# Raw weight pieces in a ring of 4608 columns instead of four places of 768

## The chip, the cores and the metric

The kernel runs on all 8 cores of one Trainium2 chip. Each core computes one half (128 tokens) of one of the four sequences of the batch, all cores run the same program on their own data, and nothing is exchanged between them. The metric is the device time of the slowest core in microseconds (us). The runs before the change took 271.46, 269.56 and 269.09 us, with a median of 269.56 us.

## The reference

A macaron block on x of shape (4, 256, 256):

```
x = x + 0.5 * ffn(layernorm(x))
x = x + gla(layernorm(x))
x = x + 0.5 * ffn(layernorm(x))      # the same weights as in the first ffn
```

`ffn` is itself a transformer layer: an RMS norm, causal softmax attention with 16 heads of width 128 (`wq`, `wk`, `wv` are 256 x 2048, `wo` is 2048 x 256), then a second RMS norm and a mixture of experts. Its gate takes a softmax over 16 experts, keeps the best 6 and renormalises. Each expert is `silu(t @ gate.T) * (t @ up.T) @ down.T` with an inner width of 176, and a shared expert of width 352 is added. `gla` is a linear attention: with `phi(x) = elu(x) + 1` on q and k it takes running sums of `k * v` and of `k` over the sequence, forms `q * kv_sum / (q * k_sum + eps)`, and projects. Everything is float32.

## The kernel before

**Stages.** A core walks through attention 0, experts 0, the linear attention, attention 1 and experts 1. In stage 0 it treats both tiles of 128 tokens of its sequence (the earlier one is needed as keys), in the last stages only its own.

**Two halves of every weight.** A float32 product on TensorE is made of fp32r passes: an operand is split into a high part (the value rounded to fp32r) and a low part (the rest). So each weight piece is transferred as raw float32 into the SBUF tensor `raw`, then copied with rounding into its high place (`ring_h`, `kept_h` and others), then `raw - high` is written to the low place. Who rounds is fixed by the set `POOL_ROUNDS`: GpSimd (POOL) at L418, or ScalarE (ACT) at L477 in `round_weights`. The subtraction at L423 is always POOL's and ends with an increment of `weight_ready`. TensorE (PE) waits for `weight_ready` in `weights` before it uses a piece.

**The list of pieces.** `ORDER` holds 104 pieces in one fixed order, numbered from 0. An attention piece is 512 columns wide (256 KB): "qk" is one head of wq and wk, "wv" and "wo" cover two heads. A piece of the experts has 512 to 768 columns. In attention 0, nine expert pieces of up to 768 columns are mixed in (`EARLY_STEPS`), which is why POOL has more to do there. Positions that matter below: 9 is the first expert piece (704 columns, rounded by POOL), 10 is "qk" of head 5, 12 is "qk" of head 6, 18 is "qk" of head 8 and 19 is "wv" of heads 8 and 9. Pieces 10, 12, 18 and 19 are rounded by ACT.

**Staging before.** `raw` has `RAW` = 4 places of `SLOT` = 768 columns, and piece n goes into place n % 4, whatever its width. SyncE (SP) issues all 104 transfers in order, and ahead of transfer n it waits until `weight_ready` has reached n - 3, that is until POOL has done with piece n - 4. `ld_raw[n % 4]` counts what has landed.

**Order on ACT.** ACT runs its instructions strictly in the written order. In attention step j it takes the high part of the transposed probabilities (L516), the exponentials of head j (L507), the high part of the next q and k (L498), the high part of the context (L522), then rounds the first weight piece of the step (L477), takes the high part of v (L490), and rounds the second piece. If a piece has not landed, all that is written behind its rounding stands still.

**Order on the vector engine (DVE).** In step j: the masked maximum (L735), the low part of the probabilities (L760), normalising (L747, L752), the low parts of q and k (L717), of the context (L767, L770) and of v (L706). In steps 2 and 3 of attention 0 it also writes the residual of one tile each (`residual`, L684), from SBUF to SBUF. PE's step begins with the transposes of the probabilities (L1167), goes on with scores, q and k, the context, v, and ends with the output projection.

**The start.** ACT's own queue loads the second tile of x, `ident`, `lnw`, `mask` and `sums`; SP's queue loads the first tile of x and then the weight pieces. ACT waits for `ident` and `lnw` before its first activation (L485), and PE runs 15 matmuls on zeros (`keep_warm`, L1095) until then.

Lines that the change touches: L70 (`RING, RAW`), L174 (`raw`), L267 (`raw_place`), L272 (`ld_raw`), L394 to L404 (SP's waits and transfers), L416 (POOL's wait) and L475 (ACT's wait).

Of the kernel before, what the change touches and what calls it, by code (L numbers as in the profile page):

```python
# [65 lines left out]
PIECE = 2 * D  # L66
UP_WIDTHS = [WIDTHS[0] + E] + WIDTHS[1:]
MOE_COLS = [(DC * WIDTHS[g], DC * UP_WIDTHS[g], len(blocks_at(g)) * D) for g in range(G)]
SLOT = max(max(cols) for cols in MOE_COLS)
RING, RAW = 8, 4  # L70
ROLLED = (6, 7, 8)
KEPT = [g for g in range(G) if g not in ROLLED]
KEPT_AT = {g: sum(sum(MOE_COLS[h]) for h in KEPT if h < g) for g in KEPT}
# [80 lines left out]
ROLL_ORDER = [(g, part) for g in ROLLED for part in range(3)]  # L154


def program(nc, x_in, att_in, gu_in, dn_in, ln_in, ident_in, mask_in, sums_in, out):
    ctx = ExitStack()
    with ctx:
# [11 lines left out]
            return both, both[:, 0:cols], both[:, cols:2 * cols]  # L171

        hT_both, hTh, hTl = hl("hT", DC * S)
        raw = sb("raw", RAW * SLOT)  # L174
        ring_h, ring_l = sb("ring_h", RING * PIECE, F32R), sb("ring_l", RING * PIECE, F32R)
        kept_h = sb("kept_h", KEPT_COLS, F32R)
        kept_l = sb("kept_l", KEPT_COLS, F32R)
# [86 lines left out]
            return {"att": att_place, "moe": moe_place, "gla": gla_place}[piece[0]](*piece[1:])  # L264

        def raw_place(n):
            a = SLOT * (n % RAW)  # L267
            return raw[:, a:a + place(ORDER[n])[0].shape[1]]


        ld_x, ld_first, ld_const = [sem(f"ld_x{t}") for t in range(TILES)], sem("ld_first"), sem("ld_const")
        ld_raw = [sem(f"ld_raw{s}") for s in range(RAW)]  # L272
        stored = sem("stored")
        pool_rounded, act_rounded = sem("pool_rounded"), sem("act_rounded")
        weight_ready = sem("weight_ready")
# [114 lines left out]
        @block.sync  # L390
        def _(sp):
            sp.dma_start(cols(X, 0), x_in[:, 0, :]).then_inc(ld_x[0], 16)
            for n, piece in enumerate(ORDER):
                if n >= RAW:  # L394
                    sp.wait_ge(weight_ready, n - RAW + 1)
                if piece[0] == "att":
                    source = att_in[ATT_ORDER.index(piece[2:])]
                elif piece[0] == "gla":
                    source = att_in[ATT_PIECES + GLA_ORDER.index(piece[1])]
                elif piece[3] == 2:  # L400
                    source = dn_in[piece[2]][:, 0:MOE_COLS[piece[2]][2]]
                else:
                    source = gu_in[2 * piece[2] + piece[3]][:, 0:MOE_COLS[piece[2]][piece[3]]]
                sp.dma_start(raw_place(n), source).then_inc(ld_raw[n % RAW], 16)  # L404
            sp.wait_ge(x_moe, TILES + 1)
            sp.dma_start(out, cols(X, OWN)).then_inc(stored, 16)
            sp.wait_ge(stored, 16)
# [3 lines left out]
        def _(pool):  # L411
            def split(n):
                piece = ORDER[n]
                hi, lo = place(piece)
                if piece in POOL_ROUNDS:
                    pool.wait_ge(ld_raw[n % RAW], 16 * (n // RAW + 1))  # L416
                    wait_for_place(pool, piece)
                    nc.gpsimd.tensor_scalar(hi, raw_place(n), 1.0, 1.0, ALU.mult, ALU.mult)\  # L418
                        .then_inc(pool_rounded, 1)
                    pool.wait_ge(pool_rounded, rounded_before(n + 1, True))  # L420
                else:
                    pool.wait_ge(act_rounded, rounded_before(n + 1, False))
                nc.gpsimd.tensor_tensor(lo, raw_place(n), hi.bitcast(F32), ALU.subtract)\  # L423
                    .then_inc(weight_ready, 1)
# [34 lines left out]
        def _(act):  # L459
# [10 lines left out]
            def round_weights(part, L, step, these=slice(None)):  # L470

                for piece in SCHEDULE.get((part, L, step), ())[these]:
                    if piece not in POOL_ROUNDS:
                        n = POSITION[piece]
                        act.wait_ge(ld_raw[n % RAW], 16 * (n // RAW + 1))  # L475
                        wait_for_place(act, piece)
                        nc.scalar.activation(place(piece)[0], raw_place(n), ACT.Copy).then_inc(act_rounded, 1)  # L477

# [985 lines left out]
```

## Time and profile before

| what | value |
|---|---|
| median of 3 runs | 269.56 us |
| the profiled execution | 269.18 us |
| its span, slowest core (4) | 267.4 us |
| spans of cores 0 to 7 | 267.1, 264.4, 265.8, 264.2, 267.4, 264.1, 266.0, 265.3 us |
| mean granted TensorE clock of cores 0 to 7 | 0.994, 1.000, 1.000, 1.000, 0.998, 1.000, 1.000, 1.000 |
| PE busy | 253.3 us (95%) |
| DVE busy | 199.2 us (74%) |
| POOL busy | 170.9 us (64%) |
| ACT busy | 157.9 us (59%) |
| packets of SP's queue (q1) | 31.41 MB, 40.5% of 16 DMA engines |

The span runs from the first to the last instruction of a core; the execution's time has 1.8 us around it. Matmuls are pipelined and their ends modelled, so that PE's 95% doesn't mean that PE was never short of work. In the page's 40 slices of 6.7 us, POOL stands at 9 tenths in nearly all of slices 3 to 9 and 17, and falls to 0 in the linear attention. The stages on core 4: attention 0 from about 10 to 90 us, experts 0 to about 155, linear attention to about 176, attention 1 to 233, experts 1 to the end.

### The profile page before, as it was taken

How to read it: one execution, taken by the hardware profiler on the slowest of the kernel's cores; microseconds unless marked ns; L12 is line 12 of the kernel's file. 1: busy time of each engine (PE TensorE's matmuls, PEld its weight loads, DVE VectorE, ACT ScalarE, POOL GpSimd, SP SyncE). 2: the span in 40 equal slices, each digit the busy share in tenths (PEclk: the TensorE clock that was granted, in tenths of full speed). 3: DMA queues.
4: the chain of work that ended last, by engine and by line, in shares of the span. 5: the costliest groups of instructions: out<-in, count | busy, mean ns of one | idle time of the engine just before them, and what ended most of it. 6: DMA issues, size and time to landing. Idle time of an engine off the chain costs nothing.

```text
span 267.4 us, 5569 instructions; the slowest of 8 cores (264.1 to 267.4 us)
## 1 busy us (share of the span) xinstructions
PE 253.3 (95%) x1847; PEld 230.7 (86%) x1847; DVE 199.2 (74%) x704; ACT 157.9 (59%) x405; POOL 170.9 (64%) x142
## 2 busy tenths in 40 slices
PE   8799898999998989999999998989999999999995
PEld 2589897999997679899999875578999999599995
DVE  4478886878787599555478988668888888578553
ACT  1677686687856476766446723136777776265551
POOL 1749797999975069989524835020999997067550
PEclk9999999999999999999999999999999999999999
DMA  6646565566573235665522340001345457125100
GB/s 136 197 119 156 154 148 168 152 158 197 160 225 100 59 105 138 192 197 162 153 81 78 105 136 0 0 6 36 119 139 167 162 150 211 46 66 173 58 0 20
DMA packets 16011, 32.29 MB, mean 121 GB/s; under 512 B 1904, under 2 KB 2672, under 8 KB 15984
## 3 DMA queue, kind: packets, MB, share of 16 engines
q1 hardware_dynamic: 15264, 31.41, 40.5%
q10 hardware_dynamic: 720, 0.53, 0.8%
q8 instruction: 15, 0.25, 0.4%
q14 instruction: 12, 0.10, 0.1%
HBM read 31.80 MB, written 0.13 MB: 119 GB/s over the span
## 4 chain that ended last, share of the span: by engine, by line
PE 48%; DVE 25%; ACT 9%; DMA 7%; POOL 7%; issue 3%; ACTq 0%; DVEq 0%
PE bank L1055 32%; ACT bank L507 4%; POOL ring_l L423 4%; PE bank L1200 3%; DMA raw<-att_dram 3%; DVE QK L717 3%; DVE work L752 3%; PE bank L1156 3%; DVE bank L735 2%; PE bank L1263 2%; DMA lnw<-ln_dram 2%; PE bank L1095 2%; DVE Vl L706 2%; DMA raw<-dn_dram 2%; DVE Cl L770 2%
## 5 line engine op out<-in xcount | busy, mean ns | idle before, releaser
L423 POOL TENSOR_TENSOR ring_l<-raw,ring_h 128x512 fp32r<-128x512 f32 (+1 forms) x82 | 115.1, 1417 | 58.2 <-ACT ring_h L477 56.6
L477 ACT ACTIVATE ring_h<-raw 128x512 fp32r<-128x512 f32 (+1 forms) x67 | 45.1, 690 | 4.0 <-DMA raw<-att_dram 3.9
L1055 PE MATMUL bank<-ring_h,hT 128*128 128x256 f32 (+1 forms) x200 | 35.9, 301 | 0.0
L507 ACT ACTIVATE bank<-bank,nmax 128x256 f32<-128x256 f32 (+1 forms) x48 | 19.7, 410 | 24.5 <-DVE nmax L735 24.5
L826 DVE SCALAR_TENSOR_TENSOR work<-work,bank 128x192 f32<-128x192 f32 (+2 forms) x54 | 15.7, 332 | 20.7 <-ACT work L562 20.6
L423 POOL TENSOR_TENSOR kept_l<-raw,kept_h 128x768 fp32r<-128x768 f32 (+3 forms) x18 | 29.7, 1663 | 0.8
L1055 PEld LDWEIGHTS bank<-ring_h,hT 128*128 128x128 f32 x200 | 30.2, 189 | 0.0
L1055 PE MATMUL bank<-hT,ring_h 128*128 128x256 f32 x192 | 28.4, 283 | 0.0
L1055 PE MATMUL bank<-kept_h,hT 128*128 128x384 f32 (+3 forms) x144 | 28.2, 317 | 0.0
L1095 PE MATMUL bank<-zeros 128*128 128x512 bf16 x85 | 24.7, 422 | 1.2 <-DVE zeros L959 1.2
L1055 PEld LDWEIGHTS bank<-hT,ring_h 128*128 128x128 f32 x192 | 25.2, 190 | 0.2 <-DVE hT L698 0.2
L1156 PE MATMUL bank<-QK 128*128 128x128 f32 (+1 forms) x144 | 24.9, 297 | 0.2 <-DVE QK L725 0.2
L1055 PEld LDWEIGHTS bank<-kept_h,hT 128*128 128x128 f32 x144 | 23.5, 188 | 0.0
L1055 PE MATMUL bank<-ring_l,hT 128*128 128x256 f32 (+1 forms) x100 | 22.2, 303 | 0.9 <-DVE Vl L706 0.9
L717 DVE TENSOR_TENSOR QK<-bank,QK 128x512 fp32r<-128x512 f32 (+2 forms) x48 | 20.8, 460 | 2.0 <-ACT QK L498 2.0
L569 ACT ACTIVATE PT<-bank 128x384 fp32r<-128x384 f32 (+1 forms) x27 | 12.6, 466 | 14.8 <-PE bank L1263 14.6
L562 ACT ACTIVATE work<-bank,half_rstd 128x384 f32<-128x384 f32 (+2 forms) x27 | 14.8, 551 | 10.9 <-PE bank L1055 9.8
L752 DVE TENSOR_SCALAR work<-bank,rinv 128x256 f32<-128x256 f32 (+1 forms) x48 | 19.6, 437 | 1.1
L418 POOL TENSOR_SCALAR ring_h<-raw 128x512 fp32r<-128x512 f32 x15 | 9.4, 624 | 16.8 <-PE bank L1055 11.2
L735 DVE CUSTOM_DVE_ANT_0 bank<-bank,mask 128x256 f32<-128x256 f32 (+1 forms) x48 | 17.7, 396 | 2.9 <-PE bank L1156 2.7
L498 ACT ACTIVATE QK<-bank 128x512 fp32r<-128x512 f32 (+1 forms) x32 | 17.4, 544 | 3.8 <-PE bank L1055 3.8
L1156 PEld LDWEIGHTS bank<-QK 128*128 128x128 f32 x144 | 19.1, 190 | 0.6 <-DVE QK L725 0.4
(161 smaller groups left out, 616.2 us busy)
## 6 DMA issues: line engine op xcount, KB each, us to landing
raw<-att_dram SPq DMA_DIRECT2D x68, 256.0 KB, 2.9
raw<-gu_dram SPq DMA_DIRECT2D x18, 384.0 KB, 3.2
raw<-dn_dram SPq DMA_DIRECT2D x10, 384.0 KB, 3.4
raw<-gu_dram SPq DMA_DIRECT2D x4, 256.0 KB, 2.8
raw<-dn_dram SPq DMA_DIRECT2D x2, 256.0 KB, 2.9
raw<-gu_dram SPq DMA_DIRECT2D x1, 368.0 KB, 4.2
raw<-gu_dram SPq DMA_DIRECT2D x1, 352.0 KB, 2.8
mask<-mask_dram ACTq DMA_DIRECT2D x1, 192.0 KB, 6.9
```

The lines of the kernel that those rows point to most:

```text
L423: nc.gpsimd.tensor_tensor(lo, raw_place(n), hi.bitcast(F32), ALU.subtract)\
L477: nc.scalar.activation(place(piece)[0], raw_place(n), ACT.Copy).then_inc(act_rounded, 1)
L498: nc.scalar.activation(QKh[:, 512 * (g % 2):512 * (g % 2) + qkn], qk_bank(g)[:, 0:qkn], ACT.Copy).then_inc(qk_hi, 1)
L507: last = nc.scalar.activation(score_bank(g)[:, a:b], score_bank(g)[:, a:b], ACT.Exp, bias=nmax[:, q:q + 1], scale=-1.0, accum_out=rsum[:, ...
L562: nc.scalar.activation(tanh_t[u % 2][:, 0:width(u)], gate_bank(u), ACT.Tanh, scale=half_rstd[:, t:t + 1])\
L717: return v.tensor_tensor(QKl[:, a + o:a + o + n], qk_bank(g)[:, o:o + n], QKh[:, a + o:a + o + n].bitcast(F32), ALU.subtract)
L735: return v.tensor_tensor_reduce(out=score_bank(g)[:, a:b], in0=score_bank(g)[:, a:b], in1=added[:, a:b], scale=-SCALE, scalar=3.0e38, op0= ...
L752: last = v.tensor_scalar(probs[g % 2][:, a:b], score_bank(g)[:, a:b], rinv[:, q:q + 1], None, ALU.mult)
L826: made = [wrote(v.scalar_tensor_tensor(tanh_t[u % 2][:, o], tanh_t[u % 2][:, o], 1.0, gate_bank(u)[:, o], ALU.add, ALU.mult)) for o in halves]
L1055: last = nc.tensor.matmul(o, a, b, start=start and n == 0, stop=stop and n == len(hi + lo) - 1, skip_group_check=not (start and stop))
L1095: nc.tensor.matmul(idle[:, :], zeros[:, 0:P], zeros[:, :], start=True, stop=True)
L1156: last = nc.tensor.matmul(score_bank(g)[:, a:a + keys], part(qk, P * m, P)[q], part(qk, qn, keys)[k], start=n == 0, stop=q == 1, skip_grou ...
```

## The change

`raw` grows from 4 x 768 = 3072 to 4608 columns and is used as a ring in which pieces lie end to end: a piece takes just its own width, and one that doesn't fit before the end goes to column 0. For each piece `FREED_BY` names the last piece whose columns it overwrites, and not less than n - 10, since `ld_raw` now has 10 semaphores (`LANDINGS`). SP's transfer n waits until `weight_ready` has reached `FREED_BY[n] + 1`. No instruction of ACT, POOL, DVE or PE is added, dropped or moved; the order of the transfers is the same.

```
-RING, RAW = 8, 4
+RING, STAGING, LANDINGS = 8, 4608, 10
...
+def piece_cols(piece):
+    return MOE_COLS[piece[2]][piece[3]] if piece[0] == "moe" else PIECE
+
+def staging_places():
+    at, freed_by, head = [], [], 0
+    for n, piece in enumerate(ORDER):
+        end = head + piece_cols(piece)
+        if end > STAGING:
+            head, end = 0, piece_cols(piece)
+        before = [m for m in range(n) if at[m] < end and at[m] + piece_cols(ORDER[m]) > head]
+        at.append(head)
+        freed_by.append(max([n - LANDINGS] + before))
+        head = end
+    return at, freed_by
...
-        raw = sb("raw", RAW * SLOT)
+        raw = sb("raw", STAGING)
...
-            a = SLOT * (n % RAW)
-            return raw[:, a:a + place(ORDER[n])[0].shape[1]]
+            return raw[:, STAGED_AT[n]:STAGED_AT[n] + piece_cols(ORDER[n])]
...
-                if n >= RAW:
-                    sp.wait_ge(weight_ready, n - RAW + 1)
+                after(sp, weight_ready, FREED_BY[n] + 1)
...
-                    pool.wait_ge(ld_raw[n % RAW], 16 * (n // RAW + 1))
+                    landed(pool, n)
```

By this rule pieces 0 to 8 wait for nothing, piece 9 (the first to wrap) waits for piece 1, piece 10 for piece 2, piece 19 for piece 12, and in general an attention piece waits for the one 7 to 9 before it, an expert piece mostly for the one 5 to 7 before it.

## Rows read from the trace of the kernel before

**Rows 1.** Spans of all cores: length, mean granted TensorE clock.

```profile
core 0: 267.1 us, clock 0.994
```

**Rows 2.** Waits of ACT on core 4: us in total, times, longest us.

```profile
ACT ring_h L477 <- DMA raw<-att_dram: 3.9, 5, 2.6
ACT kept_h L477 <- DMA raw<-dn_dram: 2.5, 1, 2.5
```

**Rows 3.** ACT's waits for attention pieces on core 0.

```profile
ACT ring_h L477 <- DMA raw<-att_dram: 2.5, 4, 1.1
```

**Rows 4.** PE in time, core 4, attention 0, transposes only: start us, us, what.

```profile
25.74 0.49 PE L1167 MATMUL bank<-ident,work 128*128 128x128 f32 x3
31.44 0.49 PE L1167 MATMUL bank<-ident,work 128*128 128x128 f32 x3
36.05 0.49 PE L1167 MATMUL bank<-ident,work 128*128 128x128 f32 x3
40.52 0.49 PE L1167 MATMUL bank<-ident,work 128*128 128x128 f32 x3
46.68 0.49 PE L1167 MATMUL bank<-ident,work 128*128 128x128 f32 x3
```

**Rows 5.** ACT in time, core 4; brackets: idle before, and its releaser.

```profile
25.58 0.63 ACT L477 ACTIVATE ring_h<-raw 128x512 fp32r<-128x512 f32 x1 [0.59 <-DMA raw<-att_dram]
...
43.14 0.63 ACT L477 ACTIVATE ring_h<-raw 128x512 fp32r<-128x512 f32 x1 [2.60 <-DMA raw<-att_dram]
```

**Rows 6.** Chain of waits, core 4: start us, us, what.

```profile
1.64 6.46 DMA lnw<-ln_dram
...
21.89 3.66 DMA raw<-att_dram
...
38.00 5.12 DMA raw<-att_dram
```

**Rows 7.** DVE in time, core 4, steps 2 and 3 of attention 0.

```profile
26.16 0.29 DVE L770 TENSOR_TENSOR Cl<-bank,Cl 128x128 fp32r<-128x128 f32 x1
26.52 0.42 DVE L706 TENSOR_TENSOR Vl<-bank,Vh 128x256 fp32r<-128x256 f32 x1
26.86 1.46 DVE L684 TENSOR_SCALAR Y<-X,mv,scales 128x256 f32<-128x256 f32 x1
...
31.98 0.29 DVE L770 TENSOR_TENSOR Cl<-bank,Cl 128x128 fp32r<-128x128 f32 x1
32.19 0.41 DVE L706 TENSOR_TENSOR Vl<-bank,Vh 128x256 fp32r<-128x256 f32 x1
32.52 0.40 DVE L684 TENSOR_SCALAR Y<-X,mv,scales 128x256 f32<-128x256 f32 x1
```

**Rows 8.** POOL in time, core 4, the same stretch.

```profile
25.20 1.71 POOL L423 TENSOR_TENSOR kept_l<-raw,kept_h 128x704 fp32r<-128x704 f32 x1
26.87 2.58 POOL L423 TENSOR_TENSOR ring_l<-raw,ring_h 128x512 fp32r<-128x512 f32 x2
31.40 2.68 POOL L423 TENSOR_TENSOR ring_l<-raw,ring_h 128x512 fp32r<-128x512 f32 x2 [1.96 <-ACT ring_h L477]
```

**Rows 9.** DVE in time, core 0, step 2.

```profile
27.66 0.29 DVE L770 TENSOR_TENSOR Cl<-bank,Cl 128x128 fp32r<-128x128 f32 x1
...
28.53 1.31 DVE L684 TENSOR_SCALAR Y<-X,mv,scales 128x256 f32<-128x256 f32 x1
```

**Rows 10.** POOL in time, core 0, the same stretch.

```profile
28.39 2.57 POOL L423 TENSOR_TENSOR ring_l<-raw,ring_h 128x512 fp32r<-128x512 f32 x2
```

**Rows 11.** PE in time, core 0, its first transposes of probabilities.

```profile
20.20 0.55 PE L1167 MATMUL bank<-ident,work 128*128 128x128 f32 x3 [0.41 <-DVE work L752]
```

**Rows 12.** The same on core 2.

```profile
18.85 0.55 PE L1167 MATMUL bank<-ident,work 128*128 128x128 f32 x3 [0.42 <-DVE work L752]
```

**Rows 13.** Stretches of core 0: length, busy us per engine, granted clock, DMA share, GB/s.

```profile
5.00:10.00 5.00, 2.55 (x11) 1.17 (x10) 1.82 (x12) 1.19 (x3) 3.47 (x4) 0.92 0.89 257
10.00:15.00 5.00, 5.00 (x29) 3.72 (x28) 3.16 (x19) 2.97 (x8) 3.20 (x4) 0.74 0.40 121
```

More of the change, by code:

```diff
@@ L154 @@
 ROLL_ORDER = [(g, part) for g in ROLLED for part in range(3)]
+def piece_cols(piece):
[11 more added lines that the diff above has]
+    return at, freed_by
+STAGED_AT, FREED_BY = staging_places()
 def program(nc, x_in, att_in, gu_in, dn_in, ln_in, ident_in, mask_in, sums_in, out):
@@ L266, in raw_place, with landed @@
         def raw_place(n):
-            a = SLOT * (n % RAW)
-            return raw[:, a:a + place(ORDER[n])[0].shape[1]]
+            return raw[:, STAGED_AT[n]:STAGED_AT[n] + piece_cols(ORDER[n])]
+        def landed(eng, n):
+            eng.wait_ge(ld_raw[n % LANDINGS], 16 * (n // LANDINGS + 1))
         ld_x, ld_first, ld_const = [sem(f"ld_x{t}") for t in range(TILES)], sem("ld_first"), sem("ld_const")
-        ld_raw = [sem(f"ld_raw{s}") for s in range(RAW)]
+        ld_raw = [sem(f"ld_raw{s}") for s in range(LANDINGS)]
         stored = sem("stored")
@@ L403, in _ @@
                     source = gu_in[2 * piece[2] + piece[3]][:, 0:MOE_COLS[piece[2]][piece[3]]]
-                sp.dma_start(raw_place(n), source).then_inc(ld_raw[n % RAW], 16)
+                sp.dma_start(raw_place(n), source).then_inc(ld_raw[n % LANDINGS], 16)
             sp.wait_ge(x_moe, TILES + 1)
@@ L474, in round_weights @@
                         n = POSITION[piece]
-                        act.wait_ge(ld_raw[n % RAW], 16 * (n // RAW + 1))
+                        landed(act, n)
                         wait_for_place(act, piece)
```

## The prediction

> **What bounds the kernel now.** I read the views in this order: spans of all cores, ACT's waits, PE in time, then ACT, DVE and POOL in time around the places where PE lost something, and the start of the slowest cores.
>
> The time is that of the slowest core, and the cores run one program, so what matters is which delays all of them share and which one had by chance. Core 4 ended last in the profiled execution, core 0 only 0.3 us before it [rows 1]. That execution took 269.18 us for a span of 267.4, so I add 1.8 us to a span. It stands 0.4 us under the median of the runs, 269.56.
>
> A change of staging can only save time in which an engine stood still for a raw piece. The reader is to see in ACT's waits on core 4 that attention pieces cost five waits and 3.9 us, 2.6 of it in one, and expert pieces one long wait of 2.5 us [rows 2]. Core 0 has 2.5 us in four waits, the longest 1.1 [rows 3]. These are upper bounds, since PE need not feel a wait of ACT. Attention 1 and experts 1 show next to nothing of the kind: there the pieces land over a microsecond before ACT reaches them.
>
> What PE felt is seen in the transposes that open each attention step. The undisturbed step takes 40.52 - 36.05 = 4.47 us. Two steps stick out on core 4: 25.74 to 31.44, 5.70 us, 1.23 too long; and 40.52 to 46.68, 6.16 us, 1.69 too long. The step at 31.44 takes 4.61, 0.14 too long [rows 4]. From step 46.68 on they keep to 4.47. So the whole of attention 0 has 3.1 us to give, on this core.
>
> **The second loss (piece 19).** ACT stood 2.60 us until 43.14 [rows 5]. The transfer was issued at 38.00 and took 5.12 us [rows 6], longer than the others by chance. It could not be issued before, as it waited for POOL to finish piece 15. In the ring it waits for piece 12, which is the first of the two products that POOL began at 31.40; half of 2.68 puts its end at 32.7 [rows 8]. Issued then, with the same flight of 5.12, it lands at 37.9, while ACT wants it at 43.14 - 2.60 = 40.54. The wait is gone with 2.7 us to spare: core 4 gains 1.7 us. A wait of 2.60 cost PE 1.69, so 0.9 of such a wait is hidden; core 0's longest, 1.1 [rows 3], costs 0.2 by that measure, and this is core 0's gain here.
>
> **The first loss (piece 10).** ACT stood 0.59 us until 25.58 for it [rows 5]; it was issued at 21.89 [rows 6], when POOL had finished piece 6. In the ring it waits for piece 2, long done by then, so it will lie there many microseconds early. But 0.59 us on ACT isn't 1.23 on PE, so the rest has another source, and DVE shows it. The residual of tile 0 took 1.46 us from 26.86, the same instruction one step later 0.40 us from 32.52 [rows 7]. On POOL, a product began at 26.87 and the pair ended at 29.45 (26.87 + 2.58), so the first of them ended near 28.2; the residual ended at 28.32 [rows 7, 8]. In the later step the residual began at 32.52, while POOL's first product (31.40 and half of 2.68) ran to about 32.7, and it was through at 32.92, with that pair of products 0.1 us longer than the other pair. So the residual gets by at the boundary between two POOL instructions: asked for 0.2 us ahead of it, it slips in; asked for just after, it stands until the next one. Core 0 repeats the miss: asked for at 28.53, product begun at 28.39, 1.31 us [rows 9, 10].
>
> The Trainium skill, "SBUF — State Buffer", Who interferes with whom, has the one shared port pair of VectorE and GpSimd as an exclusive lock, held for a whole instruction by whichever starts first. The two residuals agree (1.46 and 0.40 us). The rule would allow a loss of a whole product as well as a gain, so it is behind one of the rivals.
>
> Now what the change does to this. DVE goes from the context's low part to v's low part in 0.21 us and on to the residual in 0.33 when nothing holds it (31.98, 32.19, 32.52). In the late step the first gap was 0.36, as v's high part stood behind the late rounding on ACT [rows 7]. Without the wait the residual is asked for at 26.16 + 0.54 = 26.70, 0.17 us ahead of POOL's boundary at 26.87, and on core 0 at 27.66 + 0.54 = 28.20, 0.19 ahead of 28.39 [rows 7 to 10]. POOL itself doesn't move: its product of piece 9 (25.20 + 1.71) is bound by what is ahead of it on POOL [rows 8]. The gain is bounded by 0 (the residual still misses, ends at the same time, and nothing moves) and by 1.23. With the residual through at about 27.1 instead of 28.3 the masked maximum behind it starts 1.2 us sooner; 0.14 us, what the second residual costs a step that catches the boundary, stays. I take 1.1 us, on every core.
>
> **Experts.** The one long wait of core 4, 2.5 us [rows 2], lengthens a single unit of work by a few tenths at most, as the units of the experts are bound by PE and ACT is ahead of it. I take 0.4 for core 4 and nothing for core 0; the bounds are 0 and, for core 4, the whole 2.5.
>
> **What costs nothing.** Semaphores: ten instead of four, but no instruction more on any engine. SP's waits come earlier; behind them on SP stand only further transfers and the store at the end. ACT, POOL and DVE keep their order, so a wait taken away moves nothing past anything. Deeper transfers move the same 31.41 MB. The price is 0 as long as flights keep their length; if more were in the air and flights doubled from core 4's 3.66 us [rows 6], pieces would still be early by the added lead of three or more pieces, at 1.3 us of POOL each.
>
> **The start.** Here the change acts visibly: nine weight transfers instead of four are issued at once. Core 0's first step of transposes begins at 20.20 us, core 2's at 18.85 [rows 11, 12], and core 0 has a granted clock of 0.92 and 0.74 in the two stretches around 10 us [rows 13], 1.2 GHz for a part of them, after PE had stood waiting for the first activations (busy 2.55 of 5 us). What PE waits for is `lnw`, 6.46 us in flight on core 4 [rows 6], beside four weight pieces of 1 MB. If the engines share by turns between ACT's queue and SP's, five more pieces behind the four change nothing before 10 us: 0. The other bound is that `lnw` waits for all of them: 5 x 256 KB at 257 GB/s [rows 13] are 5.1 us. I take 0: `lnw` landed at 8.1 us, when even four pieces weren't through at that rate with the rest (1.7 MB need 6.5 us from about 2 us on), so ACT's queue wasn't served behind SP's.
>
> **Sum.** Core 0: 267.1 - 1.1 - 0.2 = 265.8. Core 4: 267.4 - 1.1 - 1.7 - 0.4 = 264.2. The slowest is now core 0, by its start, and the profiled execution would take 265.8 + 1.8 = 267.6 us. As the median of the runs stands a bit higher, I say 267.7, 0.7% under 269.56.
>
> **Rivals.**
> - *No core starts late.* Core 0's clock at the start is luck. With core 2's start the slowest is at 265.8 - 1.35 = 264.5, that is 266.3 us. For it: seven cores of eight had no such dip. Against: three runs before it lie at 269.1 and more, so late starters or late pieces are there in each. Chance 0.25.
> - *The residual still misses POOL's boundary.* The margin is 0.17 us. Then the first loss stays whole: 267.1 - 0.2 = 266.9, that is 268.7 us. For it: core 0's residual missed by 0.14 us only, so tenths decide. Chance 0.15. By the skill's lock a miss costs a whole product again, which is this case.
> - *A wait for POOL takes the place.* PE gets ahead by 1.3 to 2.8 us in attention 0 while POOL keeps its own pace there, so PE may wait for `weight_ready` and give all back, or the ring doesn't bring transfers forward as it says: 269.2 to 269.6. Against it: PE names POOL as the end of no wait in attention 0 today. Chance 0.11.
> - *Slower: the start.* The five further pieces go ahead of `lnw`, `ident` and `mask` on the 16 DMA engines. If they are shared half and half, the first step begins 2.6 us later, 270.3 us; if `lnw` comes last, 5.1 later, 272.8. It decides from the point at which `lnw` lands beyond 8.5 us. For it: the engines are 0.89 busy in that stretch [rows 13]. Chance 0.06.
>
> On the last: the Trainium skill, "DMA: Bandwidth & Descriptors", Issuing engines are not separate DMA queues, says that transfers from all issuers run on the same 16 engines and interleave, which speaks against the change at the start; the same page's Queues, rings and completion order has each engine take turns between queues by packets, by which the extra cost is 0. `lnw` in flight for 6.46 us beside 1 MB fits both; no row of this trace tells them apart.
>
> **How the numbers follow.** Forecast 267.7 us, chance 0.43, its own range 266.9 to 268.4. A measurement of this kernel can tell about 1% from no change, 2.7 us, so faster means under 266.9. That takes the case of good starts (0.25) and a small tail of the forecast (0.03): 0.28. Slower than 272.3 is only the upper part of the start's case, with a little for what I don't see: 0.04. The rest is 0.68. The range 8 in 10 runs from 266.0, under the case of good starts, to 269.3, over the missed boundary and half of the case without gain.
>
> **What would show it.** In the profile after: no wait of ACT for a raw piece over 0.2 us in attention 0 and experts 0 (step 1); the residual of tile 0 through in 0.4 to 0.6 us on most cores, and no attention step of 5.7 us (step 2); the first transposes of every core at 20.2 us or before, with `lnw` landing by 8.5 (step 3); steps of 4.47 us to the end of attention 0, attention 1 and experts 1 unchanged to 0.1 us; no wait of PE for POOL (step 4). The prediction is wrong if the 5.7 us steps stay although the pieces lie there, or if the start of all cores moves.

## The result and the profile after

The changed kernel takes 268.68 us (median of 10 runs) where the kernel before, run beside it, takes 271.28: ratio 0.9925, 95% interval 0.9901 to 0.9949. Some runs of any kernel here are slower as a whole, with one die of four cores at a lowered clock (292.5 us once for the changed kernel), and these are left out of every ratio, though not of the two medians just given. Its profiled execution took 267.91 us for a span of 266.1, again 1.8 us beside the span; the forecast for that sum was 267.6. The kernel before had medians between 269.1 and 271.3 us from one set of runs to the next, so below each kernel is given as its ratio to the kernel before on the same chip, with the 95% interval (in brackets).

The spans of all cores, with the mean granted TensorE clock:

```profile
core 0: 263.2 us, clock 1.000
core 1: 264.1 us, clock 0.999
core 2: 265.2 us, clock 0.993
core 3: 263.8 us, clock 0.999
core 4: 264.0 us, clock 1.000
core 5: 263.3 us, clock 1.000
core 6: 266.1 us, clock 0.994
core 7: 263.3 us, clock 1.000
```

The cores now lie within 3 us, and the two longest are the two with a lowered clock [before: rows 1]. What the change did is seen best on core 4, which ended last before. PE in time, transposes only, columns as in [rows 4]:

```profile
25.64 0.49 PE L1190 MATMUL bank<-ident,work 128*128 128x128 f32 x3
30.13 0.49 PE L1190 MATMUL bank<-ident,work 128*128 128x128 f32 x3
34.75 0.49 PE L1190 MATMUL bank<-ident,work 128*128 128x128 f32 x3
39.21 0.49 PE L1190 MATMUL bank<-ident,work 128*128 128x128 f32 x3
43.69 0.49 PE L1190 MATMUL bank<-ident,work 128*128 128x128 f32 x3
```

The step that took 5.70 takes 4.49 (30.13 - 25.64), the one that took 6.16 takes 4.48 (43.69 - 39.21), and the one of 4.61 is still there (34.75 - 30.13 = 4.62). DVE and then POOL on the same core, the rows that answer to [rows 7, 8]:

```profile
26.06 0.29 DVE L793 TENSOR_TENSOR Cl<-bank,Cl 128x128 fp32r<-128x128 f32 x1
26.27 0.41 DVE L729 TENSOR_TENSOR Vl<-bank,Vh 128x256 fp32r<-128x256 f32 x1
26.60 0.41 DVE L707 TENSOR_SCALAR Y<-X,mv,scales 128x256 f32<-128x256 f32 x1
```

```profile
25.10 1.70 POOL L446 TENSOR_TENSOR kept_l<-raw,kept_h 128x704 fp32r<-128x704 f32 x1
26.77 2.64 POOL L446 TENSOR_TENSOR ring_l<-raw,ring_h 128x512 fp32r<-128x512 f32 x2
```

The residual is asked for at 26.60, 0.17 us ahead of POOL's boundary at 26.77, and takes 0.41 instead of 1.46. It takes 0.40 or 0.41 on all eight cores. What PE had of it is the wait for the low part of the probabilities, which DVE writes behind the residual. First before, then after, core 4:

```profile
29.56 0.39 PE L1055 MATMUL bank<-PT,Vh 128*128 128x256 f32 x1 [0.96 <-DVE PT L760]
```

```profile
28.21 0.42 PE L1078 MATMUL bank<-PT,Vh 128*128 128x256 f32 x2
```

ACT has no wait for a raw piece on cores 4 and 6 at all, and one of 0.5 us on core 0 (2.5 us in four waits before, for attention pieces alone [rows 3]):

```profile
ACT ring_h L500 <- DMA raw<-att_dram: 0.5, 1, 0.5
```

From the first transposes to the last instruction every core now takes 245.3 to 245.4 us; before it took 246.5 to 248.7 (core 0: 267.1 - 20.20 = 246.9 [rows 1, 11]). So the eight cores differ in one thing only, when their first transposes begin. On core 6, which ends last, the start is this. First its longest chain up to there (start us, us, what), then two stretches with the columns of [rows 13], then PE in time (in brackets: idle before, releaser):

```profile
1.63 7.10 DMA lnw<-ln_dram
8.73 0.02 issue
8.75 0.20 ACT ss L508
```

```profile
5.00:10.00 5.00, 2.89 (x10) 0.96 (x8) 2.52 (x18) 1.19 (x3) 3.21 (x4) 1.00 0.95 253
10.00:15.00 5.00, 5.00 (x25) 3.95 (x26) 2.98 (x18) 2.72 (x7) 3.46 (x4) 0.66 0.98 300
```

```profile
9.59 0.84 PE L1132 MATMUL bank<-ident,Z 128*128 128x128 f32 x4 [2.11 <-ACT Z L619]
...
20.68 0.55 PE L1190 MATMUL bank<-ident,work 128*128 128x128 f32 x3 [0.42 <-DVE work L775]
```

`lnw` lands at 8.73 us, PE has stood still for 2.11 us when its next matmul starts at 9.59, and the granted clock from 10 to 15 us is 0.66, so 1.2 GHz for part of it. The six cores without a lowered clock have their first transposes 10.6 us after the first activation (core 4: 8.02 and 18.59); core 6 has them 20.68 - 8.75 = 11.9 us after it. Late landing and lowered clock together put core 6 at the end. In stretch 10 to 15 the DMA share is 0.98 here and was 0.40 on core 0 before [rows 13] (0.96 to 1.02 on all cores after, 0.39 to 0.70 before): that is the five further pieces.

### The profile page after: what moved, and what is told of

Its sections match the earlier page's. It is cut to its first block, busy times and chain, and to the rows that moved or that the text cites. A ratio compares the mean times of both kernels' runs of the same rounds, so it can differ in the third digit from the quotient of the medians.

```text
span 266.1 us, 5565 instructions; the slowest of 8 cores (263.2 to 266.1 us)
## 1 busy us (share of the span) xinstructions
PE 253.3 (95%) x1843; PEld 231.6 (87%) x1847; DVE 197.8 (74%) x704; ACT 157.9 (59%) x405; POOL 171.1 (64%) x142
## 4 chain that ended last, share of the span: by engine, by line
PE 60%; DVE 24%; ACT 7%; DMA 3%; issue 2%; POOL 2%; ACTq 0%; DVEq 0%
PE bank L1078 40%; PE bank L1223 5%; ACT bank L530 4%; PE bank L1179 4%; DVE QK L740 3%; PE bank L1286 3%; DVE work L775 3%; DMA lnw<-ln_dram 3%; PE bank L1118 2%; PE bank L1190 2%; DVE bank L758 2%; DVE Vl L729 2%; DVE Cl L793 2%; PE bank L1095 2%; DVE work L856 2%
## 5 line engine op out<-in xcount | busy, mean ns | idle before, releaser
L849 DVE SCALAR_TENSOR_TENSOR work<-work,bank 128x192 f32<-128x192 f32 (+2 forms) x54 | 15.7, 332 | 20.3 <-ACT work L585 20.2
L1078 PEld LDWEIGHTS bank<-hT,ring_h 128*128 128x128 f32 x192 | 25.8, 195 | 0.0
L740 DVE TENSOR_TENSOR QK<-bank,QK 128x512 fp32r<-128x512 f32 (+2 forms) x48 | 20.7, 460 | 3.3 <-ACT QK L521 3.3
L441 POOL TENSOR_SCALAR ring_h<-raw 128x512 fp32r<-128x512 f32 x15 | 9.4, 626 | 17.4 <-PE bank L1078 11.2
L1078 PE MATMUL bank<-hT,ring_l 128*128 128x256 f32 x96 | 19.9, 288 | 0.0
```

Source lines behind the costliest of these rows:

```text
L740: return v.tensor_tensor(QKl[:, a + o:a + o + n], qk_bank(g)[:, o:o + n], QKh[:, a + o:a + o + n].bitcast(F32), ALU.subtract)
L849: made = [wrote(v.scalar_tensor_tensor(tanh_t[u % 2][:, o], tanh_t[u % 2][:, o], 1.0, gate_bank(u)[:, o], ALU.add, ALU.mult)) for o in halves]
L1078: last = nc.tensor.matmul(o, a, b, start=start and n == 0, stop=stop and n == len(hi + lo) - 1, skip_group_check=not (start and stop))
```

## The experiments

Twelve sets of runs, one of them the changed kernel once more. "Steps" are the distances between transposes in attention 0, "the remainder" is the time from the first transposes to the last instruction, and "units" are the distances between transposes in experts 0. Edits are against the changed kernel if nothing else is said.

### Is the start worse for nine pieces in the air?

```
-        freed_by.append(max([n - LANDINGS] + before))
+        freed_by.append(max([n - (4 if n < 9 else LANDINGS)] + before))
```

> The ring as it is, but transfers 4 to 8 wait for the piece four before, as in the kernel before, so that only four weight transfers are issued at the start. Theory (queues served by turns): the start doesn't feel the five further transfers; first transposes of attention 0 between 17.5 and 20.7 us as in the kernel after, attention steps of 4.5 us, ratio to the kernel before 0.9925 within 0.002. Rival (the further transfers cost something at the start; mask and sums landed at 10.5 to 12.1 us after, 9.35 to 10.7 before): first transposes 0.3 us earlier on the median core, fewer cores with a lowered clock near 10 us, ratio 0.990 or less. Second rival (the early transfers carry the gain): the 5.7 us step comes back, ratio 0.997.

Measured: 0.9921 (0.9892 to 0.9951). First transposes between 17.46 and 21.49 us (20.7 was expected as the latest), steps and remainder as in the ring (4.5 and 245.3 to 245.4), and a mean clock below 0.997 on 15 of 64 cores (eight runs). The changed kernel itself gave 0.9925 with such a clock on 33 of 72 cores, and once more, beside the last kernels with the hold (below):

> The changed kernel once more, unchanged, beside the two, for a ratio on the same chip and a second look at its start: attention steps of 4.5 us on all cores, end 245.3 to 245.5 us behind the first transposes; if the five further transfers harm the start, more than the 26% of cores with a mean clock under 0.997 that the kernel before shows; ratio 0.9925 within 0.003. If the start was harmed by them, it lies above the run with four transfers at the start, 0.9921, by 0.002 or more.

Measured: 0.9901 (0.9869 to 0.9932); such a clock on 11 of 48 cores. What follows: holding the five pieces back is worth nothing that can be measured in time. Nor does it make the lowered clock rarer: on the same chip and beside it, the kernel before had such a clock on 57 of 216 cores and the next kernel, which issues nine pieces at once, on 17 of 64. The profiled runs do hint at a small price. The first activation, which waits for `lnw`, starts at 7.38, 7.68 and 7.68 us (mean of eight cores) in the three kernels with four pieces at the start and no hold, and at 7.75 to 8.04 in the six profiled runs with nine and no hold, 0.3 us later on average. As the cores of one run differ by more than 1 us, this is likely and not shown. The term of the start, 0, stands within 0.3%.

### How much is the lead behind piece 12 worth?

```
-        freed_by.append(max([n - LANDINGS] + before))
+        freed_by.append(max([n - (LANDINGS if n <= 12 else 4)] + before))
```

> The ring's lead for pieces 0 to 12 alone; from piece 13 on a transfer waits for the piece four before. Theory: two separate gains. The step at 26 to 31 us keeps its 4.5 us on all cores, ACT's late waits (piece 19 near 40 us, pieces 48 to 56 in experts 0) come back, and on one or two cores a step of 4.7 to 6.2 us or an expert unit of 3.9 us; ratio 0.9925 + 0.002 to 0.003, about 0.995. Rival (the lead matters all along): 5 us steps on most cores and ratio 0.998 or more. Rival (late pieces behind 12 never cost): ratio 0.9925.

Measured: 0.9928 (0.9894 to 0.9962). The step by piece 10 is 4.5 on all cores, the late pieces are back. ACT on core 2, then PE on core 2:

```profile
69.33 0.63 ACT L500 ACTIVATE ring_h<-raw 128x512 fp32r<-128x512 f32 x1 [1.99 <-DMA raw<-att_dram]
```

```profile
66.79 0.49 PE L1190 MATMUL bank<-ident,work 128*128 128x128 f32 x3
72.87 0.49 PE L1190 MATMUL bank<-ident,work 128*128 128x128 f32 x3
```

A wait of 1.99 us makes a step of 6.08, 1.61 too long; cores 5 and 6 have steps of 5.94 and 5.63, core 4 a step of 4.81 and a unit of the experts of 4.18. The remainder is 245.4 to 247.6. So the two losses are separate: the lead for pieces 0 to 12 cures the first on all cores, the lead behind them the second on the cores that have it. In the ratio this second part doesn't show; it is that of the rival in which late pieces behind 12 never cost. In the trace they do cost, but such a step costs time only if it falls on a core that also starts late; core 7 here, with no late step, ended last at 267.1 by its first transposes at 21.73, and core 2 at 267.0 by its step. Whether this explains the ratio is argued: the ring of 3072 columns (below) has short leads too, and there the time does suffer.

### Is the first loss the residual or the piece?

The kernel before, with the residual of tile 0 moved ahead of v's low part:

```
+                    if (L, j) == (0, 2):
+                        residual(0)
                     if j + 1 < H and (L, j) != EARLY_V:
                         v_low(L, (j + 1) // 2, (j + 1) % 2)
...
-                    if j in (2, 3) and j - 2 in QUERY_TILES[L]:
+                    if j in (2, 3) and j - 2 in QUERY_TILES[L] and (L, j) != (0, 2):
```

> The kernel before with one change on DVE: in step 2 of attention 0 the residual of tile 0 comes ahead of v's low part, so it is asked for about 0.5 us ahead of POOL's boundary. Staging stays at four places and piece 10 stays late. Theory (the residual waits for POOL's instruction to end): it takes 0.5 to 0.8 us instead of 1.0 to 1.5, the step of 5.7 us falls to 4.6 to 5.0 on all cores though ACT still waits 0.6 us for piece 10; ratio 0.996 to 0.997. Rival (the late piece alone makes the step long): the step stays at 5.5 us or more, ratio 1.000.

The ring, with an additional subtraction on DVE (into a part of `work` that nobody reads then) ahead of v's low part, so that the residual is asked for 0.33 us later although the piece lies there:

```
+                if (L, p, t) == (0, 1, 1):
+                    v.tensor_tensor(work[:, 0:256], v_bank, Vh[:, a:a + 256].bitcast(F32), ALU.subtract)
                 v.tensor_tensor(Vl[:, a:a + 256], v_bank, Vh[:, a:a + 256].bitcast(F32), ALU.subtract)\
```

> The ring as it is, with one DVE instruction more (a copy of v's low part into scratch, 0.33 us) ahead of v's low part in step 2 of attention 0, so the residual is asked for just after POOL's boundary. All pieces lie there early. Theory (the boundary): the residual takes 1.0 to 1.4 us again on all cores, that step is 5.6 to 5.8 us again, ratio 0.9925 + 0.004 = 0.997. Rival (staging alone): the step grows by the 0.33 us of the instruction at most, 4.5 to 4.8 us, ratio 0.993 to 0.994.

Measured: 0.9971 (0.994 to 1.0001) for the first, 0.9978 (0.9943 to 1.0014) for the second. In the first, on core 4, DVE and then POOL:

```profile
25.26 0.71 DVE L684 TENSOR_SCALAR Y<-X,mv,scales 128x256 f32<-128x256 f32 x1
26.00 0.42 DVE L706 TENSOR_TENSOR Vl<-bank,Vh 128x256 fp32r<-128x256 f32 x1
```

```profile
24.11 1.72 POOL L423 TENSOR_TENSOR kept_l<-raw,kept_h 128x704 fp32r<-128x704 f32 x1
25.78 2.58 POOL L423 TENSOR_TENSOR ring_l<-raw,ring_h 128x512 fp32r<-128x512 f32 x2
```

The residual starts 0.52 us ahead of the boundary at 25.78 and is through 0.19 us behind it, in 0.71 us. Piece 10 is as late as before, and yet the step is 4.8 to 5.0 instead of 5.6 to 5.7. In the second kernel, core 4:

```profile
26.05 0.41 DVE L731 TENSOR_TENSOR Vl<-bank,Vh 128x256 fp32r<-128x256 f32 x1
26.39 1.30 DVE L707 TENSOR_SCALAR Y<-X,mv,scales 128x256 f32<-128x256 f32 x1
```

```profile
26.23 2.58 POOL L446 TENSOR_TENSOR ring_l<-raw,ring_h 128x512 fp32r<-128x512 f32 x2
```

```profile
25.09 0.49 PE L1192 MATMUL bank<-ident,work 128*128 128x128 f32 x3
30.82 0.49 PE L1192 MATMUL bank<-ident,work 128*128 128x128 f32 x3
```

The residual is asked for 0.16 us after POOL's boundary and takes 1.30 us, and the step is 5.73 us on this core and 5.71 to 5.73 on all eight, with no wait of ACT for a raw piece on seven of them and one of 0.4 us on the eighth. This shows the cause from both sides. Of the first loss of 1.23 us, 0.7 to 0.9 go by moving the residual alone. And the step is 1.24 us longer again with all pieces in time: 0.89 of it is the longer stay of the residual (1.30 against 0.41), the rest agrees with the 0.33 us of the additional instruction. The remainder is 246.5 to 246.7 us on all eight cores. In the ratio it is 0.9978 against the 0.9921 and 0.9928 of the two kernels above, whose intervals still touch this one, so it is the traces that carry the reading.

How near the boundary is can be read on core 2 of the kernel before, DVE and then POOL:

```profile
26.95 1.54 DVE L684 TENSOR_SCALAR Y<-X,mv,scales 128x256 f32<-128x256 f32 x1
```

```profile
27.04 2.58 POOL L423 TENSOR_TENSOR ring_l<-raw,ring_h 128x512 fp32r<-128x512 f32 x2
```

A residual that starts 0.09 us ahead of POOL's next product by the profile still misses; the eight of the changed kernel, 0.16 to 0.18 us ahead, all get in. So the point at which it is decided lies between the two.

### Memory or the way of packing?

```
-RING, STAGING, LANDINGS = 8, 4608, 10
+RING, STAGING, LANDINGS = 8, 3072, 10
```

> The ring rule in the old memory: 3072 columns, so six attention pieces or four to five of the experts lie in it. Theory (a wait of ACT needs a lead of one more round trip, not nine places): piece 10 lands ahead of its rounding, the step at 26 us is 4.5 us on all cores, no step above 4.7 us in attention 0; in experts 0, where the lead is still about four, ACT's late waits of pieces 48 to 56 stay and some core has a unit of 3.8 to 4.3 us; ratio 0.993 to 0.994. Rival (the memory matters): steps above 5 us on some cores, ratio 0.996 or more.

Measured: 0.9992 (0.9968 to 1.0015), so the main expectation missed. The first step is cured on all cores (4.5), but pieces 11, 18, 19, 35 and 47 to 56 are late again, with steps of 5.04 to 5.34 on four of the eight cores and units up to 4.22; by the rule, piece 19 waits for piece 15 here, as in the kernel before. The remainder is 245.3 to 246.1 on six cores and 248.8 and 249.3 on cores 4 and 5, which also have a granted clock of 0.81 near the end (last section). So the rival came, with its sign (steps above 5 us) and its ratio: the memory matters. The clock near the end is not what makes it slow: the 4 of its 12 runs that have it have a median of 268.5 us, the other 8 one of 268.9. Why late pieces cost the ratio here and not in the second experiment (0.9928, and the intervals don't overlap) stays open, and with it how much of the gain the lead behind piece 12 is worth.

### What sets the start?

First, more matmuls on zeros ahead of the first transposes, so that PE stands still for a shorter time:

```
-            keep_warm(15, bank[0])
+            keep_warm(18, bank[0])
```

> The ring as it is, and 18 instead of 15 warming matmuls on zeros ahead of the first transposes (1.3 us longer, to 8.9 us). Theory (what is left of the slowest core is its start: the end lies 245.4 us behind the first transposes of attention 0 on every core, and a core whose PE stood idle before them is granted 1.2 GHz for a while): no core's first transposes are later than 19.3 us, no mean clock of 0.994 or less, first transposes at 18.3 to 18.6 us even on the early cores, slowest span 264.0 to 264.8, ratio 0.987 to 0.989. Rival (the start isn't set by PE's clock): late cores as before at 19.7 to 21.7 us, ratio 0.9925.

Measured: 0.9926 (0.99 to 0.9951), no gain on the ring; the expected ratio missed. In the profiled run the start is as wished: no core has a lowered clock near 10 us, first transposes 17.91 to 19.00. But cores 6 and 7 lose time at the end instead, by another clock. Core 6 and core 0, the last 42 us in three stretches, columns as in [rows 13]:

```profile
220.00:235.00 15.00, 14.52 (x92) 11.70 (x91) 10.73 (x42) 7.32 (x20) 4.63 (x5) 1.00 0.23 77
235.00:250.00 15.00, 15.00 (x98) 14.64 (x97) 10.58 (x40) 8.38 (x16) 8.65 (x6) 0.86 0.27 80
250.00:262.00 12.00, 12.00 (x80) 11.81 (x80) 6.06 (x19) 4.84 (x9) 5.34 (x3) 0.81 0.00 0
```

```profile
250.00:262.00 12.00, 10.72 (x80) 10.19 (x78) 6.00 (x19) 4.78 (x9) 3.79 (x3) 1.00 0.00 1
```

Core 6 is granted 0.81 to the end, core 0 stays at 1.00, and PE had been busy throughout on both. It costs core 6 2.5 us (remainder 247.9). By their mean clocks (0.98 on a pair of cores) five of the twelve runs have it, with a median of 268.16 us; the seven without it have 266.74. The kernel before has such runs as well, 5 of 26 beside these (last section). So this is likely noise that hides a gain at the start, but five of twelve against 5 of 26 doesn't exclude a price of the edit, and a gain isn't shown.

Second, SP holds back the third piece until `ident` and `lnw` have landed:

```
                 after(sp, weight_ready, FREED_BY[n] + 1)
+                if n == 2:
+                    sp.wait_ge(ld_first, 16 * 2)
```

> The ring as it is, but SP holds back the transfers from piece 2 on until ident and lnw have landed. Theory (they share the 16 DMA engines with the weights): the first activation, which waits for them, starts at 5.5 to 6.5 us instead of 6.9 to 8.9, the first transposes of attention 0 at 17.2 to 18.0 us on all cores, no lowered clock, slowest span 263.5, ratio 0.985. Rival (lnw is slow by its own 128 small rows): it lands at 7 to 8.5 us as before, pieces 2 and 3 become late, ratio 0.9925 or above.

Measured: 0.9884 (0.9845 to 0.9922). The first activation starts at 6.70 to 7.78 us (7.33 to 8.75 in the ring, 5.5 to 6.5 expected), the first transposes lie at 17.28 to 18.79, a mean clock below 0.997 is seen on 1 of 40 cores, and the slowest span is 264.1. Pieces 2 and 3 are now late for ACT, by 0.4 to 1.2 us in the longest wait of each core. No step is longer for it, but the first transposes come 10.6 to 11.2 us after the first activation, where the cores without a lowered clock had 10.6 throughout. The stretches of core 6 to compare with those above:

```profile
5.00:10.00 5.00, 3.80 (x15) 1.58 (x14) 2.16 (x14) 2.22 (x7) 3.74 (x4) 1.00 0.55 147
10.00:15.00 5.00, 4.92 (x38) 4.37 (x36) 3.71 (x20) 2.59 (x6) 2.92 (x3) 1.00 0.91 274
```

The same hold in the kernel before:

> The kernel before, four places of 768, with the hold of transfers from piece 2 on alone. Theory (the start and the ring are separate gains): first transposes 17.3 to 18.8 us, no lowered clock near 10 us, and the late pieces' losses stay: the step at 26 us is 5.6 to 5.8 us on most cores, now and then a step above 4.7; ratio 0.996 (the hold's 0.004 without the ring's 0.0075). Rival (the hold helps only as the ring issues more at the start): ratio 1.000 and late cores as before.

Measured: 0.9974 (0.9938 to 1.0011). First transposes at 17.52 to 18.61 us and no lowered clock. The step by piece 10 is 5.7 us on three cores and 5.35 to 5.47 on three, but on cores 1 and 3 it is 4.5 and 4.6 with a residual of 0.41 us, although the staging is the old one; core 1 has a remainder of 245.3, as in the ring. Core 2 misses the boundary and has a step of 6.35 us late in attention 0 by piece 35, whose transfer took 5.4 us; its remainder is 248.7 and it ends last at 267.3. Here the second loss sets the end, as the start no longer does.

### Moving half_residual out of POOL's way, and all together

In experts 0, `half_residual` (L839) adds from SBUF to SBUF while POOL is at its products; on core 4 its two instructions take 2.85 us. It is moved from unit 2 to unit 11, first in the ring, then with the hold as well:

```
-                    if i == 2:
+                    if i == (11, 2)[L]:
                         half_residual(L)
```

> The ring as it is, with the half residual of experts 0 (two DVE instructions SBUF to SBUF, 0.85 and 2.07 us in unit 2 beside a POOL that works without a pause) moved to unit 11, where POOL pauses. Theory (the same boundary wait as in attention 0): each takes 0.4 to 0.8 us there, the unit of 3.74 us falls to 3.5, end minus first transposes 245.4 falls to 245.1 to 245.2; in the ratio, 0.001, not to be told. Rival (they only fill idle time of DVE): 3.74 us stays, 245.4 stays.

> The two edits that gained are put together on the ring: SP holds transfers from piece 2 on until ident and lnw have landed, and the half residual of experts 0 sits in unit 11. Theory (independent sources): first transposes 17.3 to 18.8 us with no lowered clock, unit 2 at 3.48 us, end 245.0 to 245.1 us behind the first transposes, slowest span 263.0 to 263.9, ratio 0.987. Rival (no more to gain behind the hold): ratio 0.9884 or above.

Measured: 0.9943 (0.9921 to 0.9965) for the first, 0.9882 (0.9847 to 0.9917) for the second. In the trace the unit falls from 3.7 to 3.5 us on every core. The remainder falls from 245.3 to between 245.0 and 245.3 with the move, and to 245.0 to 245.1 with both edits, which is 0.1% and can't be read from either ratio. The two instructions still take 0.41 and 1.52 us in unit 11 on core 4, so one of them has a wait there too. With the hold and the move, core 0 still has a lowered clock: `lnw` landed at 8.11 us although only two pieces were ahead of it, PE stood still for 1.76, and the clock from 10 to 15 us is 0.66. So the hold likely makes such a start rarer (a mean clock below 0.997 on 6 of 40 cores here, two of them a pair of the last section, and on 1 of 40 above) and doesn't exclude it. The ring with the hold is the fastest version I ran; against the ring beside it, 0.9882 and 0.9901, the intervals overlap, so its gain over the change is likely and not shown.

### Which load sets the start?

With the hold, and on ACT's queue `lnw` and `ident` ahead of the second tile of x:

```
-            act.dma_start(cols(X, 1), x_in[:, 1, :]).then_inc(ld_x[1], 16)
-            for dst, src in ((ident, ident_in), (lnw, ln_in)):
+            for dst, src in ((lnw, ln_in), (ident, ident_in)):
                 act.dma_start(dst[:, :], src).then_inc(ld_first, 16)
+            act.dma_start(cols(X, 1), x_in[:, 1, :]).then_inc(ld_x[1], 16)
```

> The ring, SP's hold ahead of piece 2 as before, and on ACT's queue the loads in the order lnw, ident, second tile of x (were: second tile of x, ident, lnw). Theory (what sets the start is only when lnw has landed): lnw is issued 0.9 us earlier, at 0.72 instead of 1.63, and lands by 5.9 to 6.9 us instead of 6.7 to 7.8; the first activation starts 0.9 us earlier, the first transposes at 16.4 to 17.9, everything behind them unchanged (last instruction 245.3 us after the first transposes), the slowest core's span 263.0 to 263.3, ratio to the kernel before 0.985 to 0.987. Rival 1 (the vector engine's statistics are as late): they need both tiles of x and end at 6.9 us today, 3.4 us after the tiles landed near 3.5; with the second tile landing 0.9 later they end at 7.5 to 7.8, the first normalisation waits for them instead of for lnw, the first transposes stay at 17.3 to 18.8, ratio 0.988 to 0.990 as with the hold alone. Rival 2 (the flight of lnw is set by the traffic of the first three microseconds and not by its place): it lands at 6.5 to 7.8 as before and now the statistics are late too, ratio 0.990 to 0.992.

Measured: 1.0069 (1.0049 to 1.0088); all three expectations missed. Core 5, the longest chain, start us, us, what:

```profile
1.64 6.35 DMA X<-x_dram
7.99 0.02 issue
8.01 0.44 DVE stats L988
```

and PE on it:

```profile
11.73 1.09 PE L1134 MATMUL bank<-ident,Z 128*128 128x128 f32 x4 [5.70 <-ACT Z L621]
...
23.84 0.55 PE L1192 MATMUL bank<-ident,work 128*128 128x128 f32 x3 [0.42 <-DVE work L777]
```

`lnw` and `ident` land by 5.0 us on this core, and now the second tile of x, issued at 1.64 in `lnw`'s old place, flies 6.35 us; at 0.72 it needed 3.0 (core 6 of the hold alone). Rival 1 had the mechanism and lost on the size: I had put x's delay at 0.9 us, its place in the queue, where it is 4.5. In both orders the load that ACT issues third is the one that lands near 8, be it 2 KB or 128 KB. PE stood still for 4.2 to 5.9 us, every core got a lowered clock (mean 0.987 on seven, 0.993 on one), and the first transposes begin at 21.9 to 23.9 us. Behind them nothing changes, remainder 245.3 to 245.5. What makes the third load slow is open; on SP's queue piece 1 is issued at the same time, and keeping that one back too wasn't tried.

## Why the prediction came out right, and where it did not

The forecast was 267.7 us against 269.56, a ratio of 0.993; measured 0.9925. As a time it was less close: 268.68 us is 1.0 above the forecast and 0.3 outside its own range of 266.9 to 268.4, while the kernel before, beside it, stood 1.7 above the 269.56 that the forecast began from. In the profiled execution 267.6 was forecast and 267.9 measured, and that is in part luck: the remainder gained 0.3 us more than was summed for core 0, and the core that ended last was another one, core 6, which began 0.5 us later. Step by step:

- **First loss, -1.1 on every core.** Measured 1.21 on core 4 (5.70 to 4.49) and 1.22 on core 0 (5.72 to 4.50). Cause as argued, and shown by moving the residual alone, both ways. The residual was foreseen 0.17 us ahead of the boundary; it is. But this was a thinner margin than I wrote. I called the late residual on core 4 asked for just after the boundary; the rows have it at 26.86 against 26.87 [rows 7, 8], so 0.01 ahead, and on core 2 0.09 ahead was too late as well. The margin is what lies between 0.09 and 0.17. The stay of 0.14 that I left in the step went as well, so it isn't what a residual costs that catches the boundary.
- **Second loss, -1.7 on core 4, -0.2 on core 0.** Measured 6.16 to 4.48, 1.68, on core 4. On core 0 the step by piece 19 went from 4.76 to 4.47, 0.3. The rule "a wait of ACT less 0.9 us is what PE feels" was from one pair of rows; the 1.99 us of wait and 1.61 of step in the second experiment show that what is hidden varies with the step (0.4 there).
- **Experts, -0.4 on core 4.** One unit went from 3.91 to 3.54, 0.37. The unit of 3.7 stays; its reason is another instruction that waits for POOL, as the move of `half_residual` shows.
- **The waits of ACT.** I wanted none over 0.2 us in attention 0 and experts 0; core 0 has one of 0.5, and no step is longer for it.
- **Sums.** Core 4: predicted -3.2, measured by the remainder 248.7 to 245.4, -3.3. Core 0: -1.3 against 246.9 to 245.3, -1.6.
- **Waits and semaphores, 0.** PE waits for POOL once, 0.8 us at a normalisation outside attention 0; so the rival in which POOL takes the place did not come.
- **The start, 0.** As a mean effect this holds (0.9921 with the five pieces kept back). As a check it missed narrowly: I wrote that the first transposes of every core lie at 20.2 us or before with `lnw` landing by 8.5, and core 6 has 20.68 and 8.73. The kernel before had `lnw` land at 8.45 us on core 0 with a lowered clock as well, by its first transposes at 20.20 [rows 11]; so a late start needs no further pieces, and with four at the start the first experiment had one at 21.49. Of the 0.3 to 0.5 us by which the check missed, the five pieces may have their 0.3 (first experiment), likely and not shown.
- **"No core starts late", 0.25.** Over-weighted. I argued from one trace that such a clock is luck; of 27 runs of the kernel before, 24 have at least one core with a mean clock below 0.997. A late starter is the rule, so that case was nearer 0.1. It is also why the first loss came through in full: all cores had it, the late one too.

The Trainium skill, "SBUF — State Buffer", Who interferes with whom: whichever of VectorE and GpSimd starts first holds the shared ports for its whole instruction. The four residuals shown on core 4 agree, 0.41 and 0.71 us when they got in at a boundary, 1.30 and 1.46 when it was missed. The 1.54 us on core 2, begun 0.09 us ahead of POOL's product, show that the start by the profile isn't yet the moment that decides. On the DMA side, "DMA: Bandwidth & Descriptors", Queues, rings and completion order, lets each engine take turns between queues by packets; that agrees with the first experiment, where the pieces behind the first four made no difference to the ratio. Why the third load on ACT's queue took as long with 2 KB as with 128 KB, no run here shows.

## What to carry to other kernels

When all cores run one program and the slowest counts, sort the delays first into those that all cores share and those that one has by chance: of this change the shared 1.2 us came through, what the losses of single cores were worth the runs leave open, and the remaining spread is in the start. An instruction of DVE that reads and writes SBUF beside a busy POOL costs 0.4 or 1.5 us by a tenth of a microsecond (0.16 or 0.09 ahead of POOL's next start), so look where POOL's boundaries lie before blaming what comes just ahead. Once a loss is cured on all cores, follow the start of each, load by load.

## What the runs showed of the hardware

- **A second lowered clock, 0.81, near the end and on pairs of cores.** The profiled run with the ring of 3072 columns, core 4, after 1.00 up to 235 us:

```profile
235.00:250.00 15.00, 15.00 (x98) 14.65 (x97) 10.58 (x40) 8.37 (x15) 8.69 (x5) 0.87 0.42 132
250.00:262.00 12.00, 12.00 (x80) 11.81 (x79) 6.26 (x20) 4.87 (x9) 5.57 (x4) 0.81 0.00 0
```

  It costs the core 2.4 to 2.6 us, by the remainders of four cores in two profiled runs, less their late steps. Its mark in the other runs is a mean clock of 0.98 on both cores of a pair (0 and 1, 2 and 3, 4 and 5, or 6 and 7) and never on a single one: in 5 of 27, 5 of 26 and 8 of 15 runs of the kernel before, the last on another chip, in 4 of 12 with 3072 columns and in 5 of 12 with 18 matmuls on zeros. So it comes without any edit, and whether an edit makes it more frequent these counts can't tell. The Trainium skill, "TensorE: Matmul & The Clock Gate", Seeing it yourself, has a peak-current limiter that takes a whole die to 13/16, 0.8125, once three of its cores run dense matmuls. The level agrees with the rows; that it is the same thing is my reading. Here all cores were busy from 10 us on, mostly only one pair was held back, and in the two profiled runs only at the end; in this the rows differ from the page, and they decide. What triggers it stays open.
- **The flight of a load at the start depends on when ACT's queue gets it.** The second tile of x (128 KB) took 3.0 us if issued at 0.72 us and 5.5 to 6.9 over the eight cores if issued third, at 1.64. `lnw` (2 KB), issued third, took 5.0 to 7.1 us over the changed kernel and the ring with the hold. Place in the queue and time of issue weren't told apart.
- **The lowered clock near 10 us follows PE's standing still, but not by its length alone.** Idle stretches ahead of the first transposes of z of 4.2 to 5.9 us (the reordered loads) gave it on all eight cores. One of 1.76, one of 2.11 and one of 2.43 us gave it too (core 0 with hold and move, cores 6 and 2 of the changed kernel), and one of 3.25 us did not (core 1 with 3072 columns, clock 1.00 in both stretches).
